# Message passes with targets in 39 bins of 81 nodes, and node phases written out with overlapped steps

### What is the reference?

```python
# L1: messages from W1a @ [x[src], edge_attr], mean at the target, then a node MLP
h = jnp.maximum(concat([x[row], edge_attr]) @ W1a + b1a, 0.0) @ W1b + b1b
mean = segment_sum(h, col, n) / maximum(count, 1.0)
out1 = jnp.maximum(concat([x, mean, u]) @ W2a + b2a, 0.0) @ W2b + b2b
# L2: one weight for each of 8 relations, and a self loop
out2 = relu(sum_r segment_sum(where(edge_type == r, x[src] @ weight[r], 0.0), dst, n) + x @ self_loop_w.T)
# L3: two GCN layers, each with positive and negative edge weights
out3 = relu(gcn(h, src, tgt, wp, W2p, b2p, n) - gcn(h, src, tgt, wn, W2n, b2n, n))   # h: the same with W1p, W1n
```

### What does the change do?

Targets are put into 39 bins of 81 nodes instead of 25 tiles. A round has three bins, so there are again 13 rounds of 25 chunks of 3 slot tiles, and each slot tile belongs to one bin (128 slots). The one-hot matrix of a chunk has 3 x `BIN_ROWS` columns (a bin that crosses a tile has up to three pad rows, so 84) instead of 4 x 128, and a chunk is added up with three matmuls instead of four. In `rp` the looked-up chunks are added in three matmuls of 64 columns per slot tile, all into one sum, instead of one of 192 columns, and the adding of the three parts after the pass goes. The sums now lie by bin: ScalarE copies them to `totals`, and the sync engine's DMAs place them into `acc`, one DMA for each bin and tile.
The node phases' hardware loops are written out. Two buffers each for the loaded input, its transpose and (for up to 128 columns) the product let the next step's load and transpose go ahead of this step's product; in `relation_table` ScalarE takes the product out of PSUM and makes the first piece.

```diff
-CAP = 192
+CAP = P
 SLOTS = 3
-NPAIR = (NT + 1) // 2
-NCHUNK = NPAIR * NT
+SPAN = 81
+BINS = -(-N // SPAN)
+NTRIPLE = BINS // SLOTS
+NCHUNK = NTRIPLE * NT
...
+def bin_rows(b):
+    row = lambda n: n // TN * P + n % TN
+    first, last = row(b * SPAN), row(min(b * SPAN + SPAN, N) - 1)
+    if last % P == TN - 1:
+        last += P - TN
+    return first, last + 1
+
+BIN_ROWS = max(end - first for first, end in map(bin_rows, range(BINS)))
...
-        hot_dst = sb("hot_dst", [P, DST_SLOTS, 2, 2, P])
+        hot_dst = sb("hot_dst", [P, DST_SLOTS, SLOTS, BIN_ROWS])
...
             def _(sp):
+                def place(j):
+                    sp.wait_ge(evacuated, j + 1)
+                    for b in bins_of(j):
+                        for m, rows_now, tile, at in bin_parts(b):
+                            sp.dma_start(k.acc[at:at + rows_now, tile, 0:wide],
+                                         totals[m:m + rows_now, j % 2, b % SLOTS, :]).then_inc(placed[j % 2], 16)
...
-                    v.tensor_tensor(to[:, c % DST_SLOTS, :, :, :],
-                                    k.windows[:, :, :].unsqueeze(2).broadcast_to([P, 2, 2, P]), targets(c),
-                                    ALU.is_equal).then_inc(dst_made, 1)
+                    shape = [P, SLOTS, BIN_ROWS]
+                    v.tensor_tensor(to[:, c % DST_SLOTS, :, :], k.bin_lane[:, :].unsqueeze(1).broadcast_to(shape),
+                                    slots(k.slot_dst, c).unsqueeze(2).broadcast_to(shape), ALU.is_equal)\
+                        .then_inc(dst_made, 1)
...
                 dve.sem_inc(left_free, 1)
-                dve.wait_ge(evacuated, NPAIR)
+                dve.wait_ge(evacuated, NTRIPLE)
+                for y in range(2):
+                    dve.wait_ge(placed[y], parts_placed(y, NTRIPLE))
...
-                if relations:
-                    chain.link(v.tensor_tensor(k.table[:, :, 0:D], k.table[:, :, 0:D], k.table[:, :, D:2 * D], ALU.add))
-                    v.tensor_tensor(k.acc[:, :, 0:D], k.acc[:, :, 0:D], k.table[:, :, 0:D], ALU.add)
...
                 def evacuate(j):
                     act.wait_ge(added, (j + 1) * NT)
...
+                    if j >= 2:
+                        act.wait_ge(placed[j % 2], parts_placed(j % 2, j))
+                    nc.scalar.activation(totals[:, j % 2, :, :], sum_bank(j), ACT.Copy).then_inc(evacuated, 1)
...
-                    for w in range(min(2, NT - 2 * j)):
-                        for s in range(2):
-                            if not relations:
-                                hot, got, width_now = hot_dst, msg[:, c % MSG_SLOTS, w + s, :], cols
-                            elif looks_up(c):
-                                hot, got, width_now = hot_dst16, msg[:, LOOKUP_NO[c] % MSG_SLOTS, w + s, :], 3 * D
-                            else:
-                                hot, got, width_now = hot_dst, rows[:, n % ROW_SLOTS, w + s, :], D
-                            last = nc.tensor.matmul(sum_bank(j)[:, w, 0:width_now], hot[:, c % DST_SLOTS, w, s, :], got,
-                                                    start=i == 0 and w == 0 and s == 0, stop=True,
+                    for s in range(SLOTS):
+                        to, first, y = sum_bank(j)[:, s, :], i == 0 and s == 0, c % DST_SLOTS
+                        if relations and looks_up(c):
+                            for piece in range(3):
+                                got = msg[:, LOOKUP_NO[c] % MSG_SLOTS, s, piece * D:(piece + 1) * D]
+                                last = nc.tensor.matmul(to, hot_dst16[:, y, s, :], got, start=first and piece == 0, stop=True,
+                                                        skip_group_check=True)
+                        else:
+                            got = rows[:, n % ROW_SLOTS, s, :] if relations else msg[:, c % MSG_SLOTS, s, :]
+                            last = nc.tensor.matmul(to, hot_dst[:, y, s, :], got, start=first, stop=True,
                                                     skip_group_check=True)
...
-                        with dve.Fori(0, NSTEP - 1) as i:
-                            dve.wait_ge(turned, i + 1)
-                            dve.sem_inc(dve_fence, 1)
-                            self.load(i + 1).then_inc(staged, 1)
-                            store_step(i)
-                        store_step(NSTEP - 1)
+                        load_step(0)
+                        for i in range(NSTEP):
+                            if i + 1 < NSTEP:
+                                load_step(i + 1)
+                            if i:
+                                dve.wait_ge(stored, i)
+                            dve.wait_ge(taken if self.take else out_sum, i + 1)
+                            self.store(i, out_bank(i)).then_inc(stored, 1)
...
+                        turn(0)
+                        for i in range(NSTEP):
                             if self.w_mid is not None:
+                                middle(i)
+                            if i + 1 < NSTEP:
+                                turn(i + 1)
+                            multiply(i)
...
 def relation_table(k, pieces):
...
+    def take(act, i, ps):
+        if i >= 2:
+            act.wait_ge(phase.inner, (i - 2) * 2 + 1)
+            act.wait_ge(phase.sent[i % 2], 16 * (i // 2))
+        k.nc.scalar.activation(part(i, 0), by_relation(ps[:, 0:NB:2, :]), ACT.Copy)
+        return k.nc.scalar.activation(wide[i % 2], ps, ACT.Copy)
+
     def store(i, ps):
...
-        v.tensor_copy(wide[:, :, :], ps).then_inc(phase.inner, 1)
-        v.wait_ge(phase.inner, i * 4 + 1)
-        v.tensor_copy(part(0), value).then_inc(phase.inner, 1)
-        v.wait_ge(phase.inner, i * 4 + 2)
-        v.tensor_tensor(rest, value, part(0), ALU.subtract).then_inc(phase.inner, 1)
...
```

More of the change, by code:

```diff
@@ L128, in link, with bin_parts @@
         self.eng.wait_ge(self.sem, self.n)
+def bin_rows(b):
[5 more added lines that the diff above has]
+BIN_ROWS = max(end - first for first, end in map(bin_rows, range(BINS)))
+def bin_parts(b):
+    first, end = bin_rows(b)
+    edge = min(end, (first // P + 1) * P)
+    return [(m, stop - start, start // P, start % P) for m, start, stop in
+            ((0, first, edge), (edge - first, edge, end)) if stop > start]
 def by_lookup(c):
@@ L150, in __init__ @@
         self.minus_lane = sb("minus_lane", [P, 1])
-        self.windows = sb("windows", [P, 2, P])
+        self.bin_lane = sb("bin_lane", [P, BIN_ROWS])
+        self.bin_first = sb("bin_first", [P, BINS])
         self.all_rows = sb("all_rows", [P, NT, P], INT16)
@@ L253, in _ @@
                 v.tensor_copy(k.ident16[:, :], k.ident[:, :])
-                v.tensor_copy(k.windows[:, :, :], ints[:, :, :])
+                v.tensor_copy(k.bin_lane[:, :], ints[:, :])
+                chain = Chain(dve, step)
+                chain.link(v.tensor_copy(bins[:, :], bins_i[:, :]))
+                magic_round(v, chain, k.bin_first[:, :], bins[:, :], 1.0 / TN, -0.496)
+                v.scalar_tensor_tensor(k.bin_first[:, :], k.bin_first[:, :], float(P - TN), bins[:, :], ALU.mult, ALU.add)
                 v.tensor_copy(k.lane[:, :], lane_i[:, :])
@@ L271, in edge_slots @@
         w, src, dst = (sb(n, [P, ET]) for n in ("w", "src", "dst"))
-        s_tile, d_tile, top, live, key = (sb(n, [P, ET]) for n in ("s_tile", "d_tile", "top", "live", "key"))
+        s_tile, d_bin, top, live, key = (sb(n, [P, ET]) for n in ("s_tile", "d_bin", "top", "live", "key"))
         same, last_key, rank, pair = (sb(n, [P, ET]) for n in ("same", "last_key", "rank", "pair"))
@@ L384, in _ @@
                 dve.sem_inc(row_in, 1)
[L386 to L396, removed]
+                triple = pair
+                magic_round(v, chain, triple[:, :], d_bin[:, :], 1.0 / SLOTS, -0.33)
+                chain.link(v.scalar_tensor_tensor(dst[:, :], triple[:, :], -float(SLOTS), d_bin[:, :], ALU.mult, ALU.add))
+                chain.link(v.scalar_tensor_tensor(rank[:, :], rank[:, :], float(SLOTS), dst[:, :], ALU.mult, ALU.add))
+                chain.link(v.scalar_tensor_tensor(pair[:, :], triple[:, :], float(NT), s_tile[:, :], ALU.mult, ALU.add))
+                chain.link(v.tensor_scalar(pair[:, :], pair[:, :], float(SLOTS * P), -float(SLOTS), ALU.mult, ALU.add))
+                chain.link(v.tensor_tensor(pair[:, :], pair[:, :], rank[:, :], ALU.add))
                 chain.link(v.tensor_tensor(pair[:, :], pair[:, :], live[:, :], ALU.mult))
@@ L1142, in edge_pass, with parts_placed @@
         left_dst = k.big
-        wide = 3 * D if relations else cols
+        wide = cols
+        totals = sb("totals", [BIN_ROWS, 2, SLOTS, wide])
+        placed = [sem("placed0"), sem("placed1")]
+        bins_of = lambda j: range(j * SLOTS, (j + 1) * SLOTS)
+        def parts_placed(y, triples):
+            return 16 * sum(len(bin_parts(b)) for j in range(y, triples, 2) for b in bins_of(j))
         def key_bank(n):
@@ L1173, in _ @@
```

(88 more changed lines are left out.)

105 lines of the change are left out of this document (37 added, 68 removed).

### Where does the old version spend its time?

The page is one execution under the profiler, slowest core; times in us unless marked ns, Lnnn a source line. Parts: engine busy times, 40 slices in busy tenths (PEclk is TensorE's granted clock), DMA queues, the critical chain, the costliest instruction groups (busy, mean ns, idle before and its releaser), DMA issues. The chain is left out here.

```text
span 4507.8 us, 87703 instructions
## 1 busy us (share of the span) xinstructions
PE 3275.0 (73%) x30511; PEld 2681.0 (59%) x30511; DVE 3639.6 (81%) x7791; ACT 1444.8 (32%) x2737; POOL 1513.9 (34%) x1197
## 2 busy tenths in 40 slices
PE   0088888822833833849999856999994999769996
PEld 0055555520210211239999735999994999669996
DVE  7788898838979979958888636988885999767777
ACT  0045555511512512529999611333331000000000
POOL 0066777725546446400000003888881000000000
PEclk9999999956966967969999856999996999889998
DMA  8857676744844835826666201111111333122221
GB/s 325 321 156 183 194 203 198 204 140 161 262 140 133 264 116 162 263 93 189 182 188 189 89 12 55 22 21 21 22 22 15 85 81 81 44 60 70 70 69 45
DMA packets 398800, 580.70 MB, mean 129 GB/s; under 512 B 74508, under 2 KB 287075, under 8 KB 397997
## 3 DMA queue, kind: packets, MB, share of 16 engines
q1 hardware_dynamic: 351293, 441.38, 33.5%
q0 software_dynamic: 37728, 66.91, 5.7%
q10 hardware_dynamic: 9360, 66.90, 3.6%
HBM read 340.05 MB, written 234.93 MB: 128 GB/s over the span
## 5 line engine op out<-in xcount | busy, mean ns | idle before, releaser
L1202 POOL DMA_INDIRECT rp_rows<-rel_rows,slot_rel x390 | 519.0, 1331 | 328.5 <-POOLq L116 210.0
L1050 PE MATMUL psum<-a_probs,z 128*65 128x512 f32 (+1 forms) x1050 | 447.1, 559 | 143.6 <-DVE a_probs L991 143.5
L815 POOL DMA_INDIRECT slots<-bc_rec,idx x496 | 478.2, 964 | 207.9 <-issue 139.2
L1025 ACT ACTIVATE a_tops<-a_tops,a_s_low 128x1024 f32<-128x1024 f32 (+2 forms) x300 | 284.1, 947 | 568.7 <-DVE a_tops L982 568.7
L454 POOL DMA_INDIRECT slots<-h,idx x192 | 331.7, 1728 | 352.2 <-DMA h<-recs 303.4
L1236 DVE TENSOR_SCALAR rp_hot_src<-rp_key_rows,lane 128x384 bf16<-128x384 f16 x1560 | 384.5, 317 | 74.6 <-ACT rp_key_rows L1361 38.9
L1451 PE MATMUL psum<-rel_pieces,rp_hot_src 128*128 128x192 bf16 x4680 | 424.2, 248 | 4.6 <-DVE rp_hot_src L1236 4.4
L1050 PEld LDWEIGHTS psum<-a_probs,z 128*65 128x65 f32 x1050 | 122.1, 138 | 469.2 <-DVE a_probs L991 330.4
L1451 PEld LDWEIGHTS psum<-rel_pieces,rp_hot_src 128*128 128x128 bf16 x4680 | 392.3, 99 | 6.6 <-DVE rp_hot_src L1236 5.8
L1483 PE MATMUL psum<-sp_msg,sp_hot_dst 128*128 128x128 f32 x2500 | 358.9, 286 | 4.3 <-DVE sp_msg L1277 4.3
L1483 PE MATMUL psum<-ep_msg,ep_hot_dst 128*128 128x131 f32 x2500 | 352.1, 282 | 3.9 <-DVE ep_hot_dst L1244 3.9
(11 more groups left out here) (375 smaller groups left out, 6790.8 us busy)
## 6 DMA issues: line engine op xcount, KB each, us to landing
a_counts<-edge_counts SPq DMA_DIRECT2D x150, 512.0 KB
slots<-big ACTq DMA_DIRECT2D x65, 1005.0 KB
ep_rec<-slots SPq DMA_DIRECT2D x65, 1005.0 KB, 5.9
edge_counts<-bc_counts SPq DMA_DIRECT2D x12, 3125.0 KB
hot_rows<-ep_hot_src SPq DMA_DIRECT2D x325, 96.0 KB, 4.7
sp_hot_src<-hot_rows SPq DMA_DIRECT2D x325, 96.0 KB, 1.9
sq_hot_src<-hot_rows SPq DMA_DIRECT2D x325, 96.0 KB, 1.9
a_counts<-edge_counts SPq DMA_DIRECT2D x75, 282.5 KB
```

The source lines that it names most:

```text
L815: pool.indirect_dma_start(k.slots, bass.IndirectOffsetOnAxis(k.idx[:, first + t:first + t + 1], 0), rec[:, j, t, :], None).then_inc(scatte ...
L1025: nc.scalar.activation(tops[:, cols], tops[:, cols], ACT.Exp, bias=s_low[:, s:s + 1])\
L1050: last = nc.tensor.matmul(sums[:, a:b], k.z[:, s, 0:D + 1], probs[:, a:b], start=s == 0, stop=True, skip_group_check=True)
L1202: pool.indirect_dma_start(rows[:, n % ROW_SLOTS, s, 0:width], None, table, bass.IndirectOffsetOnAxis(k.slot_rel[:, at:at + 1], 0))\
```

### How fast was the old version?

| | |
|---|---|
| time before, median of 3 (lowest to highest) | 4509.23 us (4499.83 to 4542.04) |
| the profiled execution's own time; its span | 4509.55 us; 4507.8 us |
| busy share of the span: TensorE, VectorE, ScalarE, GpSimd | 73%, 81%, 32%, 34% |
| pass `ep` | about 2.02 to 2.55 ms of the span |
| node phases `em`, `nm`, `rt` | 2.58 to 2.76 ms |
| pass `rp` | 2.77 to 3.39 ms |
| pass `sp` | 3.47 to 3.90 ms |
| pass `sq` | 3.97 to 4.45 ms |
| GpSimd's 390 fetches in `rp` (page, group L1202) | 519.0 us busy, 1331 ns each; idle before them 111.8 us by issue, 6.7 us by TensorE |

### Faster or slower?

Change in run time: -7.3%.

The changed kernel took 4186.06 us (median of 10 runs, 4172.98 to 4206.41) against 4514.44 us (10 runs): ratio 0.927, 95% interval 0.9239 to 0.9301. The profiled execution took 4179.08 us with a span of 4177.3 us, 330.5 us shorter than the span of before.

What follows compares the result with a forecast made beforehand. The prediction took TensorE to set the pace, with VectorE in sp, ScalarE next in ep and GpSimd in rp. Gains 88 + 85 + 40 + 10 + 50 - 8 = 265 us gave 4245 us, range 4160 to 4330.

Steps and rivals of the forecast that it cites:

- two records fewer in each of 325 chunks: Second GCN pass (sq): two fp32 records fewer save 0.24 us a chunk, 78 us, taking 120 ns a record.
- 10 us for smaller weights: Second GCN pass (sq): weights of 84 instead of 128 columns may shorten the six remaining records; 10 us allowed.
- VectorE follows: First GCN pass (sp): the one-hot matrix falls from 692 to about 420 ns, so VectorE keeps up; 85 us gained.
- ScalarE becomes the limit: Edge pass (ep): ScalarE, 1.51 us a chunk before, limits the pass near 1.52 us; 40 us gained.
- GpSimd issues 62 fetches in 100 us: Relation pass (rp): 390 fetches take 629 us, the whole pass, so TensorE's and VectorE's savings are mostly slack; 10 us gained.
- 25 us in the relation table: Relation table: TensorE waited 34.1 us for VectorE; with ScalarE sharing the work about 25 us gained.
- 25 us in the others: Other six node phases: overlap of steps gains 25 us together.
- Placing the sums by DMA costs 2 us a pass: End of each of the four passes: placing sums by DMA costs about 2 us, 8 us in all.
- The way to the other side: Placing DMAs stall one-hot row loads, TensorE losing 8 us in each of 52 rounds; near 4650 us; slower: chance 0.03.

### Why was the prediction right in its range, and wrong about two passes and the relation table?

**Main cause.** The four message passes gave 327 us of the 330.5 us, and the largest part of that is TensorE's shorter adding up: three fp32 matmuls a chunk instead of four. Three things are shown. (1) A fourth fp32 matmul with zero weights, put back alone into every chunk, lengthened the edge pass (`ep`) and the first and second GCN pass (`sp`, `sq`) by 62, 69 and 70 us. It puts back 650 fp32 records a pass (two to a matmul) where the change had removed 550; at these prices the removed ones are worth about 53, 58 and 59 us of the gains of 68, 85 and 82 us, an estimate. The rest goes with weights of 84 instead of 128 columns and was not tried apart. (2) In the relation pass (`rp`), VectorE's one-hot matrix of targets put back alone from 252 to 513 elements lengthened the pass from 542.8 to 666.9 us; GpSimd's fetches came late, and 74 us went again when two thirds of the fetching was left out as well. (3) The first GCN pass needed TensorE's and VectorE's part together: 388 us with the fourth matmul and the 513 elements both put back, 388 with the fourth matmul alone, 369 with the 513 elements alone, 319 with neither, and 404 before the change.

**The second GCN pass: two records fewer in each of 325 chunks, 78 us, and 10 us for smaller weights.** The mechanism was right, and the sum (88 us predicted, 81.7 measured) came close by luck. The 78 us count 650 records, while only 550 of 2500 go; these are worth about 59 us at the measured 108 ns a record. The 10 us for the weights were too small: with both parts put back the pass stayed 11 us shorter than before although it had 100 records more, so the rest is about 22 us by the same price. It goes with the weights of 84 columns, whose load takes 154 ns instead of 192; that they cause it is not shown.

**The first GCN pass: VectorE follows, 85 us.** Right in size and mechanism: 85.0 us, with TensorE at 100% and VectorE at 99.7% after, as before. TensorE's shorter adding up alone would have ended at the 369 us that the pass took with VectorE's 513 elements. The 85 us had no sum of their own and leaned on that of the second GCN pass, so that they were met to the decimal is luck. VectorE's 99.7% before the change was not its need: nearly the same operations (513 elements for 512) filled 404 us then and passed in 369 us once TensorE had three matmuls a chunk.

**The edge pass: ScalarE becomes the limit at 1.52 us a chunk, 40 us.** This step was wrong in size; the gain was 68 us, at 1.40 us a chunk. The prediction took ScalarE's busy time, 91.6% of 1.65 us, as its need. The whole pass before and after:

```profile
2022.00:2549.00 527.00, 524.91 (x6329) 517.82 (x6330) 428.31 (x954) 483.06 (x977) 0.00 (x0) 0.99 0.59 180
...
2033.00:2493.00 460.00, 453.33 (x5774) 444.81 (x5775) 335.61 (x956) 453.92 (x977) 0.00 (x0) 0.99 0.68 209
```

ScalarE's busy time (the fourth) fell from 483 to 454 us with the same 977 operations, while the means of its three kinds rose (522 to 575, 582 to 619 and 607 to 661 ns): they overlap more when they follow one another without a wait, so a busy share below 100% held more time than the engine needed. ScalarE is now level with TensorE, both near 99%; which of them ends the pass is not shown.

**The relation pass: GpSimd issues 62 fetches in 100 us, so its 390 fill the pass, and what TensorE and VectorE save is slack: 10 us.** This step failed; the gain was 91.9 us. The rate of 62 was taken as GpSimd's own limit. But a fetch has no fixed length: its mean was 1331 ns before, 1062 in the changed kernel and 1429 with only VectorE's one-hot matrix of targets enlarged, while the shortest was 940 to 943 ns in all three. Most long fetches end right behind a run of eight VectorE operations that make one-hot source rows: with VectorE's matrix enlarged 94 of the 100 fetches over 1.7 us do, and 39 of the 290 shorter ones. With two thirds of the fetching left out, the kernel before took 593.5 us in this pass instead of 634.7, so about 41 us went with late fetches (TensorE's own waits for rows were 30.4 us). The other 51 us down to 542.8 are, by subtraction, TensorE's and VectorE's shorter work; the two were not told apart in this pass. Before the change TensorE was busy 94.5% and waited for rows 30 us in all; both said that it was near its own limit. In the changed kernel it is at 100% and waits for no fetched row.
The Trainium skill, on the page "SBUF — State Buffer" in "Who interferes with whom", states that VectorE and GpSimd share a pair of ports that one of them holds for a whole instruction, and that `tensor_scalar` in a two-port mode takes it. The lengthened fetches here agree with that. Which part of a fetch is held up was not measured, nor that these operations run in such a mode, and many fetches are not held: in the changed kernel 149 of 390 lie wholly within such a run and stay under 1.7 us.

**The node phases: 25 us in the relation table, 25 us in the others.** The relation table gave 5.1 us: this step failed too. ScalarE did take over the copy, but a step still took 18.9 us, against 18.6 before, because TensorE's program has the transpose of the next step ahead of a product that is ready, and the transpose waits for a load behind VectorE's store. With transpose and product swapped the phase took 78.7 instead of 91.3 us. The other phases gave 34 us in the table, near the 25 us put down for them together, but in part for a reason that I had not thought of: the node MLP (`nm`) fell from 54.3 to 37.8 us, where TensorE's clock rose. Windows in that phase, of the kernel before and then of the changed one:

```profile
2610.00:2650.00 40.00, 29.75 (x95) 21.25 (x95) 4.70 (x10) 7.50 (x10) 0.00 (x0) 0.50 0.00 0
...
2561.00:2570.00 9.00, 7.84 (x25) 5.69 (x26) 1.41 (x4) 2.20 (x3) 0.00 (x0) 0.50 0.01 2
2570.00:2585.00 15.00, 12.68 (x71) 9.45 (x69) 3.38 (x8) 5.08 (x7) 0.00 (x0) 0.91 0.00 0
```

Before the change the granted clock was 0.50 (1.2 GHz) over these 40 us, with TensorE busy 29.75 of them. In the changed kernel TensorE is busy 7.84 of the first 9 us at 0.50; the next 15 us have a mean of 0.91, which reaches 1.00 (2.4 GHz) within them, and steps of 7.8 us become 3.3 us. The phase between the two GCN layers gained 12.2 us with the left tile ahead of it; its steps took 5.0 to 7.9 us before and 3.4 to 3.6 us after. The small phases gained little: steps of the self loop took 4.65 us after and 4.6 before.

**Placing the sums by DMA costs 2 us a pass, 8 us.** The sign was right and the size was not: 28 us. The end of the first GCN pass in the changed kernel:

```profile
3649.89 0.49 ACT L1454 ACTIVATE sp_totals<-psum 84x384 f32<-84x384 f32 x1 [23.04 <-PE psum L1534]
3650.40 3.17 SPq L1200 DMA_DIRECT2D acc<-sp_totals  x4
3655.12 0.36 SPq L1244 DMA_DIRECT2D sp_left_rec<-slots  x1
3657.47 0.15 DVE L1366 CAST sp_left_no<-sp_left_rec 128x1 int32<-128x1 f32 x1 [8.79 <-DMA sp_left_rec<-slots]
```

The load of the left tile now stands in the sync engine's queue behind the placing DMAs, and is issued 5.2 us after ScalarE began to copy out the last sums; before the change it was issued 2 us ahead of that copy. Each tail grew by 6.7 to 7.3 us.

**The way to the other side,** placing DMAs that hold up the loads in every round by 8 us, did not happen: in no pass of the changed kernel is TensorE idle for more than 7 us in all (the edge pass, where its busy share went from 99.6% to 98.6%).

The predicted gain, 265 us, lies 65 us below the span's 330.5, mainly because the two errors of the relation and edge pass (110 us) outweighed those of the tails and the relation table (40 us). That the time fell within the range is in part luck: with the tails and the relation table as predicted it would have been some 40 us lower, about 4146 us and below the range's 4160, an estimate.

### What carries over to other kernels?

An engine that is seldom idle is not thereby the limit: before its rate or mean duration is multiplied out, its shortest record is to be compared with the mean, and the long ones with what another engine was doing when they ended. Where two engines are both near 100%, work has to go from both: in the first GCN pass VectorE's smaller matrix alone saved nothing (388 us either way), TensorE's third matmul alone 19 us, and the two together 69 us. When a loop is written out to overlap steps, each engine's program order decides whether they do: work that is ready must not stand behind work that waits.

### What did the runs show of the hardware that was not expected?

GpSimd's indirect fetch is held up by VectorE without either touching the other's data: 0.94 us at best, mostly 2.1 to 2.8 us where it ended right behind a run of eight 128x384 `tensor_scalar` operations from fp16 to bf16 that had begun within it. More of these runs do not mean more long fetches: in the changed kernel they cover more of the pass (about 71% against 57% with VectorE's matrix of targets enlarged), and 10 fetches are long instead of 100. How the two streams lie against each other would explain that; it was not tested.

A bf16 weight load of 84 columns was not shorter than one of 128 but longer (mean 120 against 98 ns), while in fp32 it was shorter (154 against 192 ns):

```profile
L1501 PEld LDWEIGHTS psum<-rel_pieces,rp_hot_src 128*128 128x128 bf16 x4680 | 387.3, 98 | 3.6 <-DVE rp_hot_src L1289 3.3
...
L1530 PEld LDWEIGHTS psum<-rp_msg,rp_hot_dst 128*84 128x84 bf16 x1755 | 86.0, 120 | 0.0
...
L1534 PEld LDWEIGHTS psum<-sq_msg,sq_hot_dst 128*84 128x84 f32 x1950 | 216.3, 154 | 0.0
```

The Trainium skill, on the page "TensorE: Matmul & The Clock Gate" in "Weight-path perf modes — Fast Weight Load (FWL) and DoubleRow", states that the fast weight load needs 128 columns and a type other than fp32; these rows agree with it, though they do not show that this mode is what the shorter weights lack.
